# Router products by chunks inside the norm blocks, and filler matmuls on TensorE between the stages

**Profiler page.** One profiled execution on the slowest core, in us unless ns is written; L12 is line 12 of the kernel. 1 busy time (PEld: TensorE's weight loads), 2 busy tenths in 40 slices (PEclk: granted clock), 3 DMA queues, 4 the chain that ended last, 5 costly groups with the idle time before them and its releaser, 6 DMA issues. The chain is left out here.

```text
span 2228.0 us, 41487 instructions
## 1 busy us (share of the span) xinstructions
PE 1885.1 (85%) x12274; PEld 1050.4 (47%) x12275; DVE 1422.6 (64%) x3045; ACT 1060.3 (48%) x2109; POOL 555.3 (25%) x545
## 2 busy tenths in 40 slices
PE   3795599999999999999499569999779539997785
PEld 3695122333233223232389545454567326665574
DVE  6666588888788788882567674442533537774533
ACT  2223237777677677778222423333323416665333
POOL 1564100000000000000156326667047400000275
PEclk7897669999999999999699789999799759998898
DMA  4564200000000000000076200000335221110155
GB/s 86 182 204 138 78 11 12 13 18 17 13 12 12 13 13 20 14 1 1 20 227 206 66 1 1 0 1 1 78 104 151 60 101 45 48 43 21 41 156 137
DMA packets 107466, 131.78 MB, mean 59 GB/s; under 512 B 26251, under 2 KB 65803, under 8 KB 107275
## 3 DMA queue, kind: packets, MB, share of 16 engines
q1 hardware_dynamic: 95179, 107.88, 15.7%
q0 software_dynamic: 9984, 20.47, 3.3%
q10 hardware_dynamic: 2112, 1.05, 0.2%
HBM read 107.09 MB, written 21.76 MB: 58 GB/s over the span
## 5 line engine op out<-in xcount | busy, mean ns | idle before, releaser
L1323 DVE TENSOR_REDUCE full_part_max<-ps 128x1 f32<-128x512 f32 x1024 | 635.6, 683 | 102.3 <-PE ps L1216 101.4
L1309 ACT ACTIVATE full_p<-ps 128x512 f32<-128x512 f32 x1024 | 538.8, 601 | 268.6 <-PE ps L1229 266.6
L1216 PE MATMUL ps<-full_ks,full_qs 72*128 72x512 bf16 x1024 | 403.6, 402 | 25.6 <-DMA full_ks<-ones_bf 25.6
L1229 PE MATMUL ps<-full_qs,full_ks 75*128 75x512 bf16 x1024 | 385.8, 387 | 9.5 <-issue 5.1
L1242 PE MATMUL ps<-full_p,full_vh 128*32 128x512 f32 x2048 | 276.2, 612 | 0.8 <-ACT full_p L1309 0.7
L1229 PEld LDWEIGHTS ps<-full_qs,full_ks 75*128 75x128 bf16 x1024 | 97.9, 98 | 315.1 <-ACT full_p L1309 236.9
L1216 PEld LDWEIGHTS ps<-full_ks,full_qs 72*128 72x128 bf16 x1024 | 101.0, 99 | 188.6 <-DVE full_part_max L1323 90.3
L1323 DVE TENSOR_REDUCE window_top<-ps 128x1 f32<-128x384 f32 (+1 forms) x256 | 130.8, 537 | 69.1 <-PE ps L1207 68.9
L1187 POOL COPY full_vh<-xn 128x128 f32 (+1 forms) x16 | 4.6, 292 | 678.7 <-PE ps L1242 678.7
L1309 ACT ACTIVATE window_p<-ps 128x384 f32<-128x384 f32 (+1 forms) x256 | 117.8, 480 | 112.8 <-PE ps L1207 108.3
L1714 POOL TENSOR_TENSOR wide_total<-wide_total,wide_p 128x512 f32<-128x512 f32 x112 | 142.8, 1275 | 72.4 <-ACT wide_p L1812 66.7
(11 more groups left out here) (518 smaller groups left out, 3066.5 us busy)
## 6 DMA issues: line engine op xcount, KB each, us to landing
moe0a_experts_w<-in_L_ffn_W SPq DMA_DIRECT2D x78, 256.0 KB
moe0b_experts_w<-in_L_ffn_W SPq DMA_DIRECT2D x78, 256.0 KB
moe1a_experts_w<-in_L_ffn_WuT SPq DMA_DIRECT2D x39, 256.0 KB
moe1b_experts_w<-in_L_ffn_WuT SPq DMA_DIRECT2D x39, 256.0 KB
full_qs<-parts_scratch SPq DMA_DIRECT2D x48, 96.0 KB
full_ks<-parts_scratch SPq DMA_DIRECT2D x16, 288.0 KB
window_qs<-parts_scratch SPq DMA_DIRECT2D x48, 96.0 KB
window_ks<-parts_scratch SPq DMA_DIRECT2D x16, 288.0 KB
```

Of the source, the lines that this page charges most:

```text
L1216: last = nc.tensor.matmul(bank, qs[t.s][0:ROWS, qt * P:(qt + 1) * P], ks[t.s][0:ROWS, keys], start=True, stop=not head.MASKED)
L1229: last = nc.tensor.matmul(bank, ks[t.s][:, kt * P:(kt + 1) * P], qs[t.s][:, queries], start=True, stop=not head.MASKED)
L1309: nc.scalar.activation(p[:, ring, p_cols], exp_bank(t, v)[:, 0:queries.stop - queries.start], ACT.Exp, scale=w.scale).then_inc(exp_ready, 1)
L1323: nc.vector.tensor_reduce(to[:, u:u + 1], max_bank(t, u)[:, 0:keys.stop - keys.start], AX.X, ALU.max).then_inc(max_taken, 1)
```

**Starting point.**

| what | us |
|---|---|
| median of three runs (2224.78 to 2236.43) | 2229.14 |
| the profiled execution, its own time | 2229.78 |
| span of the profiled execution | 2228.0 |
| TensorE busy | 1885.1 (85%) |
| VectorE busy | 1422.6 (64%) |
| ScalarE busy | 1060.3 (48%) |
| GpSimd busy | 555.3 (25%) |
| granted TensorE clock, mean over the span | 0.904 |

**Task.**

```python
# x: 2048 tokens x 128, float32
x = x + causal_mean(layernorm(x))
x = x + moe0(layernorm(x))              # top 2 of 8 experts: silu(x W1 + b1) * (x W2 + b2), then W3
x = x + attention_16_heads(layernorm(x))         # "full"
x = x + moe0(layernorm(x))
x = x + attention_2_heads_rotary(layernorm(x))   # "wide"
x = x + moe1(layernorm(x))              # top 2 of 8 experts: gelu(x Wu + bu) Wd, and a shared expert
x = x + attention_16_heads_window(layernorm(x))  # "window"
x = x + moe1(layernorm(x))

def router_of_moe0(xt):                 # moe1: sigmoid, then top 2
    logits = xt @ Wr + br
    pr, idx = top_k(logits, 2)
    return softmax(pr), idx
```

**Change tried.** The router products move from `route` into the blocks that make the rows: after each chunk is copied to `xnT`, its four tiles are multiplied. In `project_out` the turn of the first chunk now waits until all four chunks of the projection are added (`y_added`), and the turn of a chunk stands ahead of the products of the one before. The semaphore of the logits is now shared by all layers. `keep_streaming` issues matmuls of the bf16 identity with a 384-column table into PSUM bank 7, which nothing reads; it is called in `route` (only where there is no shared expert), at the start and the end of `experts`, and in `project_out`.

```diff
+def keep_streaming(nc, m, count, bank=7):
+    for _ in range(count):
+        nc.tensor.matmul(m.ps[:, bank, 0:3 * P], m.ident_bf[:], m.far[:], start=True, stop=True)
+
+def route_logits(nc, m, pe, n, b, router):
+    pe.wait_ge(n.out, b + 1)
+    if b == 0:
+        pe.wait_ge(m.router_loaded, 4 * 16)
+    for i in range(4 * b, 4 * b + 4):
+        last = nc.tensor.matmul(m.ps[:, 0, i * E:(i + 1) * E], m.xnT[:, i * P:(i + 1) * P], router, start=True, stop=True)
+    last.then_inc(m.logits_ready, 1)
...
 # start, TensorE
+            norm_turn(nc, m, pe, second, 0, 4)
+            pe.wait_ge(mean_used, NT)
             for b in range(CHUNKS):
-                norm_turn(nc, m, pe, second, b, 4 + b)
+                if b + 1 < CHUNKS:
+                    norm_turn(nc, m, pe, second, b + 1, 5 + b)
+                route_logits(nc, m, pe, second, b, w.router)
...
 # route, TensorE
-            pe.wait_ge(m.router_loaded, 4 * 16)
-            for i in range(NT):
-                last = nc.tensor.matmul(m.ps[:, 0, i * E:(i + 1) * E], m.xnT[:, i * P:(i + 1) * P], w.router,
-                                        start=True, stop=True)
-            last.then_inc(logits_ready, 1)
...
             shared_expert(block_steps(0))
+            if not w.shared:
+                keep_streaming(nc, m, 30)
             pe.wait_ge(chosen_ready, 1)
...
             shared_expert(block_steps(1))
+            if not w.shared:
+                keep_streaming(nc, m, 40)
             for c in range(CH):
...
                 shared_expert(between[c])
+                if not w.shared:
+                    keep_streaming(nc, m, 6)
 # route, VectorE
-            dve.wait_ge(logits_ready, 1)
+            dve.wait_ge(m.logits_ready, CHUNKS * stores)
...
 # experts, TensorE
+            keep_streaming(nc, m, 18)
             transpose_x(Step(0, 0, RING))
             steps(pe, step)
             finish_y(Step(0, LAST, RING), {})
+            if norm:
+                pe.wait_ge(y_loaded[1], K * 16)
+                keep_streaming(nc, m, 18)
             for b in range(CHUNKS if norm else 0):
                 norm_turn(nc, m, pe, norm, b, b)
+                keep_streaming(nc, m, 8 if b == 0 else 5)
...
 # project_out, TensorE
+            pe.wait_ge(y_added, CHUNKS)
+            norm_turn(nc, m, pe, norm, 0, 0)
+            keep_streaming(nc, m, 7)
             for b in range(CHUNKS):
-                norm_turn(nc, m, pe, norm, b, b)
+                if b + 1 < CHUNKS:
+                    norm_turn(nc, m, pe, norm, b + 1, b + 1)
+                route_logits(nc, m, pe, norm, b, router)
+                keep_streaming(nc, m, 3)
```

More of the change, by code:

```diff
@@ L305, in route @@
 def route(nc, m, name, w, load, stores):
-    logits_ready = m.sem(f"{name}_logits_ready")
     exp_asked = m.sem(f"{name}_exp_asked")
@@ L1383, in _, with project_out @@
             normalize(Step(0, LAST, RING))
-def project_out(nc, m, name, w, after):
+def project_out(nc, m, name, w, after, router):
     bank_ready = m.sem(f"{name}_turned")
@@ L1862, in _, with attention_wide @@
             dve.wait_ge(out_used, ITEMS)
-def attention_wide(nc, m, name, w, after):
+def attention_wide(nc, m, name, w, after, router):
     with ExitStack() as ctx:
@@ L1874, in attention_wide @@
         attend_wide(nc, m, name, w, c)
-    project_out(nc, m, f"{name}_out", w, after)
+    project_out(nc, m, f"{name}_out", w, after, router)
 def start_loads(nc, transfers, loaded):
@@ L1981, in memory @@
     m.router_loaded = ctx.enter_context(nc.semaphore("router_loaded"))
+    m.logits_ready = ctx.enter_context(nc.semaphore("logits_ready"))
     m.xn_stored = ctx.enter_context(nc.semaphore("xn_stored"))
@@ L2046, in network @@
             with nc.cleanup_on_exit():
-                attention_narrow(nc, m, "full", narrow0, FullHead, "moe0b_ln")
+                attention_narrow(nc, m, "full", narrow0, FullHead, "moe0b_ln", w.router)
             with nc.cleanup_on_exit():
@@ L2051, in network @@
         with nc.cleanup_on_exit():
-            attention_wide(nc, m, "wide", wide, "moe1a_ln")
+            attention_wide(nc, m, "wide", wide, "moe1a_ln", m.router[:, 1, :])
         with ExitStack() as layer1:
@@ L2058, in network @@
             with nc.cleanup_on_exit():
-                attention_narrow(nc, m, "window", narrow1, WindowHead, "moe1b_ln")
+                attention_narrow(nc, m, "window", narrow1, WindowHead, "moe1b_ln", w.router)
             with nc.cleanup_on_exit():
@@ L2066, in moe, with attention_narrow @@
     experts(nc, m, f"{name}_experts", w, after, out, rotary, attention)
-def attention_narrow(nc, m, name, w, head, after):
+def attention_narrow(nc, m, name, w, head, after, router):
     project_heads(nc, m, f"{name}_in", w)
     attend(nc, m, name, w, head)
-    project_out(nc, m, f"{name}_out", w, after)
+    project_out(nc, m, f"{name}_out", w, after, router)
 def kernel(**inputs):
```

**Estimate beforehand.** Between experts and attentions, short VectorE, ScalarE and GpSimd steps, not TensorE, were taken to set the time. Gains of 6 + 10.5 + 4 + 4.5 + 1 = 26 us gave 2203 us, range 2190 to 2221.

**Effect.** New time over old: 0.9944, so faster.

| what | us |
|---|---|
| median after, 6 runs (2210.84 to 2221.35) | 2216.36 |
| median before, the same comparison, 6 runs (2220.05 to 2236.43) | 2229.47 |
| ratio after to before, 95% interval | 0.9944 (0.9917 to 0.997) |
| the profiled execution after: its own time, its span | 2219.85, 2218.0 |
| granted TensorE clock, mean over the span, before and after | 0.904, 0.935 |

A forecast was written before the change was run, and what follows sets the result against it.

The forecast's parts named there:

- The three output projections: Output projections: moved router products give 3.5 us each, 10.5 in all, after the new wait and queueing on TensorE.
- Streaming holds the clock: Routing and expert starts: streaming passes hold TensorE's full clock; about 2 us a stage could come back.
- The forecast's price of a pass at the half clock: Streaming passes of 384 columns: 0.32 us each at the half clock, estimated from 8 passes of 78 in 0.68 us.
- The way to the other side: Clock stays half; overruns: routing 8 us in two stages, projections 3, expert starts 2 each; 2255 us; slower by over 0.5%: 0.05.
- Starts of the experts: First expert tiles at full clock: 4 us over four stages, after GpSimd's gathers swallow half.
- Routing, 1 us gain forecast: Routing stages: a gain of about 1 us.
- Projections behind the experts: Projections behind the three expert stages start cold; 1.5 us back in each, 4.5 in all.
- The opening stage: Start of the kernel: three quarters of the router products move ahead of the last copy, nothing new in the way; 6 us.

**Why the prediction was wrong.**

The kernel went from 2229.47 to 2216.36 us. A gain of 26 us and 2203 us had been forecast, with a range of 2190 to 2221; the direction and the range held, but the gain was half. The steps of the forecast, the main failure first; the sizes of stretches are from one trace a kernel:

**The three output projections.** The forecast took 3.5 us from each, 10.5 in all, because three quarters of the router products (6.97 us at the half clock) move ahead of the last copy. It had seen that a new wait and the streaming passes would queue there and took something off, but too little: the three stretches took 80.05 us before and 80.00 after. This is the main cause of the shortfall. The wait is there for the passes: they write PSUM bank 7, which in this stage holds the fourth chunk of the projection until VectorE has added it. It leaves TensorE idle for 4.04 us, and the next turn runs at the half clock; from there on 19 passes at 0.30 us and products at 1.57 us a chunk stand in one queue, and in two of the three projections the clock did not come back (0.62 and 0.73 over the stretch, 0.62 and 0.74 before). With wait and passes both taken out, the same stretches took 68.08 us, 11.92 less, at a granted clock of 0.74, 0.63 and 0.79. With the wait left in and only the passes out they took 70.36, with the passes left in and only the wait out 71.40. So the products' move, together with the turns issued a chunk ahead, was worth 12 us here, a little more than forecast, and wait and passes together ate it; either alone left most of it. In the time of the kernel this shows only in part: with both taken out it took 2212.76 us, 3.6 less than with the change and within the scatter, while the full attention and the experts, which that edit left alone, were 3.52 and 3.93 us longer in its trace.

**Streaming holds the clock.** That was the forecast's premise for the experts and for what follows them. In the routing it held in the main: in the second expert layer the 30 and the 40 passes took 5.04 and 6.66 us at a granted clock of 1.00, inside waits that had been 6.49 and 7.92 us (in the first expert layer the 30 began at the half clock and took 7.08). It was wrong inside the projections, where with the wait taken out the clock fell to half between passes in two of the three although the first turn found it at full; with the passes doubled the clock was 0.93, 0.79 and 0.93, and the three stretches took 79.47 us, no gain over before. The forecast's price of a pass at the half clock, 0.32 us, does not follow from the row that it names (8 passes of 78 columns in 0.68 us would by proportion give 0.42 us for 384 columns), but the passes did take 0.30 us there.

The way to the other side that the forecast named was a clock that stays at half, with passes overrunning the routing by 8 us in each of two stages, each projection by 3 us and each expert start by 2 us, and a kernel of 2255 us. These terms add up to 33 us and 2262 us; 2255 comes out only with the opening's 6 and the routing's 1 us taken off, which it does not say. Part of it happened: two of the three projections became longer, by 1.83 and 1.61 us. The routing of the first layer (45.92 us, 46.03 before) and the expert starts did not.

**Starts of the experts, 4 us forecast.** The expert stages became 7.04 us shorter (518.93 to 511.89). That the passes do it is shown from both sides: 520.27 us with no pass anywhere, 511.62 with the passes and the router products put back. The size is less sure: the six kernels with these passes took between 511.6 and 516.2 us, the two without them 518.9 and 520.3, so the gain lies between about 3 and 9 us. The term was of the right kind and probably too small; whether half of it goes to GpSimd's gathers, as the forecast assumed, no run here shows.

**Routing, 1 us gain forecast.** The second layer's routing lost 4.22 us (62.87 to 67.09). The router products had been covering ScalarE's table load (1.28 us) and the DMA of the shared weights; once they were gone VectorE waited 0.85 us longer in each stage for the load, and 2.27 us longer in the third expert layer for the ranks behind the shared expert. With the products put back the same two stages took 62.64 us. What mattered was not the length of the load but what lay over it. The Trainium skill, "ScalarE: Activation LUTs", section "What ACT_TABLE_LOAD costs", gives about 1283 ns for any such load, and the trace's 1.28 us agrees.

**Projections behind the experts, 4.5 us forecast.** Half the forecast's step held: TensorE did start warm (the first ten products of the full attention's projection took 4.53 us, 6.09 before). But the step took TensorE for the limit there, and 0.82 us came back over three stages. Timelines of the first of them, before and then after:

```profile
221.89 4.50 POOL L953 TENSOR_TENSOR x_res<-x_res,aob 128x2048 f32<-128x2048 f32 x1 [7.84 <-POOLq L2044]
...
225.46 2.09 DVE L937 TENSOR_TENSOR full_in_left<-full_in_value,full_in_parts 128x512 f32<-128x512 f32 x2 [6.89 <-ACT full_in_parts L916]
```

```profile
213.82 4.52 POOL L977 TENSOR_TENSOR x_res<-x_res,aob 128x2048 f32<-128x2048 f32 x1 [7.62 <-POOLq L2075]
...
216.44 3.05 DVE L961 TENSOR_TENSOR full_in_left<-full_in_value,full_in_parts 128x512 f32<-128x512 f32 x2 [5.73 <-ACT full_in_parts L940]
```

Counted from GpSimd's start, VectorE's two subtractions begin 0.95 us earlier (2.62 in place of 3.57 us) and take 0.96 us longer. In both traces they end 1.16 and 1.15 us after GpSimd's addition does (227.55 behind 226.39, 219.49 behind 218.34), so most likely that is what they waited for; no run moved the addition. The Trainium skill, "SBUF — State Buffer", section "SBUF: two separate sides", has a VectorE operation with two SBUF inputs and a GpSimd operation that reads SBUF exclude each other for the whole instruction; the trace agrees. In the wide attention's projection it went another way: 96 products took 10.96 us, 13.46 before, but the last 56 turns ahead of the attention took 7.97 us, 6.30 before. For the third stage the cause stays open.

**The opening stage, 6 us forecast,** came out at 6.29, in part by luck: the forecast's reason, three quarters of 6.97 us moved, gives only 5.2. In the trace the last products end at 35.37 us, and ScalarE issues its stores until 34.61 in any case, so that part of the fourth quarter was hidden as well.

Two parts, alone, came to more than the whole in the medians: the products by chunks with no pass anywhere took 2214.70 us, 13.6 below the kernel before on the same chip, and the passes in the routing and around the experts without moved products 2224.01 us, 5.1 below; together 18.7 us, and the change had 13.1. The difference of 5.6 us is within the three intervals (about 3, 5 and 6 us either way), so it is not shown.

**What to carry to other kernels.**

Filler work on an engine is free only where its queue is empty until the next real instruction arrives; price it at the lower clock, at which it started here behind a wait of 4 us, and add it to the real work that was moved into the same wait. Ask of a wait that filler needs for its own buffer (here a PSUM bank) what the engine does meanwhile. When long work is moved away from a place, list what it had been covering there: a table load and a DMA each became a wait once the 7 us over them were gone.

**What the runs showed of the hardware.**

A busy TensorE is not a fast one: the router products, 6.53 us busy of 7, stayed at a granted clock of 0.50 before the change, and in the projections with the passes and without the wait the clock fell to half among turns, products and passes that left gaps of only 0.6 to 0.8 us (eight products took 1.02 us and, three microseconds later, 1.71).

The full attention, which no edit touched, took 804.27 us before and between 804.78 and 809.35 us in the changed kernel and the six experiments. All of them stall twice, at the turns of its loop. Busy time by stretch of the kernel before, around the first of them:

```profile
584.10:588.10 4.00, 4.00 (x26) 1.06 (x26) 4.00 (x8) 2.67 (x6) 0.00 (x0) 1.00 0.03 7
588.10:592.10 4.00, 1.34 (x7) 0.42 (x5) 1.06 (x2) 0.64 (x2) 0.00 (x0) 0.77 0.14 40
592.10:596.10 4.00, 4.00 (x14) 0.79 (x13) 1.42 (x3) 1.75 (x3) 0.29 (x1) 0.50 0.20 74
```

TensorE is idle for 2.3 to 3.1 us, put down to "issue", and VectorE and ScalarE stop with it; the clock then falls to 0.50, and a head that otherwise takes 47 us takes 50 to 56, in some traces the next one more than 47 too. In each of these stalls, two in each of the eight traces, the queues that bring instructions started two or three packets. The Trainium skill, "Runtime: NRT & Kernel Launch", section "Instruction fetch mechanics", says that a taken branch to code outside the fetched pages makes the engine wait for the fetch; that would fit. No run here took the loop away, so the cause is not shown. How much the heads at the stalls lose differs from kernel to kernel: in the kernel without wait and passes in the projections the two heads took 51.89 and 55.22 us and the one behind them 48.86 (from result to result), in the changed kernel 52.83, 52.63 and 46.94. These 3.57 us cover the 3.52 by which its full attention was longer. Whether the edit or chance decides this, one trace a kernel does not tell.
